# Layer norm, keys and queries of a self-attention drawn into the stage ahead of it, its second half scaled by ScalarE, evacuations placed between the steps of a sort

**Trace summary.** One profiled execution on the slowest core, in us unless ns is written; L12 is line 12 of the kernel. 1 busy time (PEld: TensorE's weight loads), 2 busy tenths in 40 slices (PEclk: granted clock), 3 DMA queues, 4 the chain that ended last, 5 costly groups with the idle time before them and its releaser, 6 DMA issues.

```text
span 880.7 us, 13873 instructions
## 1 busy us (share of the span) xinstructions
PE 794.9 (90%) x5418; PEld 642.8 (73%) x5418; DVE 583.6 (66%) x1104; ACT 384.5 (44%) x718; POOL 288.8 (33%) x245
## 2 busy tenths in 40 slices
PE   6988628888899999996899999997998999999998
PEld 4555317744688888885798988875675698998988
DVE  6554999569687888764465556547775484939381
ACT  3323523324267777751565546552444531304040
POOL 4000880013721211112565646571334232323200
PEclk9999957889999999998999999998999999999999
DMA  9940000094468999927143333200003210101001
GB/s 341 420 179 34 1 0 1 2 395 178 125 259 317 343 343 342 315 54 257 41 172 135 121 119 111 107 1 1 28 3 116 76 47 29 32 38 49 1 1 48
DMA packets 23586, 114.09 MB, mean 130 GB/s; under 512 B 2497, under 2 KB 9953, under 8 KB 11745
## 3 DMA queue, kind: packets, MB, share of 16 engines
q1 hardware_dynamic: 20450, 109.02, 32.8%
q0 software_dynamic: 3072, 4.20, 2.4%
HBM read 107.97 MB, written 5.24 MB: 129 GB/s over the span
## 4 chain that ended last, share of the span: by engine, by line
PE 73%; DVE 18%; ACT 4%; issue 3%; DMA 1%; POOL 0%; DVEq 0%; ACTq 0%; POOLq 0%
PE psum L135 37%; PE psum L1708 6%; PE psum L1410 3%; DVE arena L1114 2%; PE psum L1744 2%; DVE f_hT_hi L2224 2%; PE psum L1754 2%; PE psum L2091 2%; PE psum L686 2%; PE psum L1395 1%; PE psum L1720 1%; DVE arena L1537 1%; DVE arena L1113 1%; DVE arena L1538 1%; PE psum L1683 1%
## 5 line engine op out<-in xcount | busy, mean ns | idle before, releaser
L1510 DVE TENSOR_TENSOR we_lo<-arena,we_hi 128x1024 fp32r<-128x1024 f32 x80 | 96.0, 1218 | 21.7 <-ACT we_hi L1461 21.7
L2185 ACT ACTIVATE arena<-psum,bcol 128x512 f32<-128x512 f32 x64 | 44.0, 689 | 114.4 <-PE psum L135 88.3
L1461 ACT ACTIVATE we_hi<-arena 128x1024 fp32r<-128x1024 f32 x80 | 80.8, 1056 | 0.0
L135 PE MATMUL psum<-f_w_lo,f_hT_hi 128*128 128x256 f32 x256 | 72.4, 283 | 0.0
L135 PE MATMUL psum<-f_w_hi,f_hT_hi 128*128 128x256 f32 x256 | 72.4, 283 | 0.0
L135 PE MATMUL psum<-f_w_hi,f_hT_lo 128*128 128x256 f32 x256 | 72.3, 283 | 0.0
L1635 POOL DMA_INDIRECT acc_rows<-w_even,arena x16 | 26.6, 1662 | 126.1 <-DMA acc_rows<-w_even,arena 97.2
L1708 PE MATMUL psum<-arena 128*128 128x257 f32 x256 | 62.5, 387 | 1.0 <-DVE arena L1927 0.9
L2076 POOL CAST f_w_hi<-arena 128x2048 fp32r<-128x2048 f32 x8 | 16.0, 1996 | 138.1 <-PE psum L135 59.8
L2226 DVE TENSOR_TENSOR f_hT_lo<-arena,f_hT_hi 128x512 fp32r<-128x512 f32 x64 | 57.2, 894 | 2.2
L135 PE MATMUL psum<-we_hi,c_xgT_hi 128*128 128x512 f32 x128 | 53.8, 420 | 3.4 <-DVE c_xgT_lo L1564 3.4
(11 more groups left out here) (295 smaller groups left out, 2161.3 us busy)
## 6 DMA issues: line engine op xcount, KB each, us to landing
arena<-in_ctxT SPq DMA_DIRECT2D x16, 1028.0 KB, 9.0
arena<-in_ctx SPq DMA_DIRECT2D x16, 1024.0 KB
arena<-in_we_g SPq DMA_DIRECT2D x16, 1024.0 KB, 7.8
arena<-in_we_u SPq DMA_DIRECT2D x16, 1024.0 KB, 10.4
arena<-in_we_d SPq DMA_DIRECT2D x16, 1024.0 KB, 4.9
arena<-in_f_w SPq DMA_DIRECT2D x8, 1024.0 KB, 4.9
arena<-in_ctx_last SPq DMA_DIRECT2D x8, 512.0 KB
w_odd<-in_w SPq DMA_DIRECT2D x1, 2048.0 KB, 21.4
```

The source lines that it names most:

```text
L135: r = pe.matmul(o, lhsT[i][at_l], rhs[j][at_r], start=(start and n == 0), stop=(stop and n == 2))
L1461: act.activation(we_part(we_hi[e % 2], i), we_part(we[e % 3], i), ACT.Copy).then_inc(c_whi, 1)
L1510: dve.tensor_tensor(we_part(we_lo[e % 3], i), we_part(we[e % 3], i), we_part(we_hi[e % 2], i).bitcast(F32), ALU.subtract).then_inc(c_wlo, 1)
L2185: act.activation(f_tmp[c % 2], bank[c % 4][:, :], ACT.Gelu, bias=bcol[:, K_BE1 + e * 8 + m:K_BE1 + e * 8 + m + 1]).then_inc(f_gel, 1)
```

**Timings so far.**

| what | value |
|---|---|
| three runs | 882.21 us median, 878.65 to 882.87 |
| the profiled execution | 882.66 us, span 880.7 us, mean granted clock 0.957 |
| busy: PE, PEld, DVE, ACT, POOL | 794.9, 642.8, 583.6, 384.5, 288.8 us |
| last values matmul of stage a (L382) ends | 56.53 us |
| last transposing read of half 0 (L1096) and first sort step (L1113) start | 83.44 and 84.73 us |
| last sort step of half 0 starts, scan (L1121) starts | 108.49, 109.64 us |
| first sort step of half 1, scan start | 122.66, 146.51 us |
| query evacuations of half 1 (L880 x2) in the sort of half 0 | 92.17 us, 1.25 us |
| start to start of the projection's weight loads (L570 x16, half 0) | 0.86 us up to 69 us, 0.43 us behind it |
| values of half 0 (L579, L580), and one projection of a group in stage a (L402, L404) | 75.36 to 79.52 us, and 0.98 us |
| w_odd (weights of stage b) issued at 40.93 us | 1024.0 KB, landed 12.2 us later |

**Reference program.**

```python
x = x + _L0_xattn_ref(_layernorm(x), ctx_1024, W, b)       # stage a
x = x + _L0_attn_ref(_layernorm(x), w_attn, b_attn, ...)   # stage b
x = x + _L0_ffn_ref(_layernorm(x), ...)                    # stage c, then d, e, f
# _L0_xattn_ref(proj_p, proj_q, W, b): softmax attention onto a context of 257 rows
trans_q = einsum('bqh,oh->bqo', proj_q, W) + b
att = softmax(einsum('bph,bqh->bpq', proj_p, trans_q))
out = relu(einsum('bph,oh->bpo', einsum('bpq,bqh->bph', att, proj_q), W) + b)
# _L0_attn_ref(x, ...): 16 heads of 16, causal, 32 tokens
q, k, v = split(x @ w_attn + b_attn, 3)
att = sparsemax(where(causal, q @ k.T / 4, -inf))          # sorts each row of 32 logits
out = (att @ v) @ w_proj + b_proj
```

**Change tried.** The first half's layer norm, its transposes, and its key and query projection are issued from inside the last steps of stage a: the square root behind the last exponential, the scaling behind normalize(6), the transposes behind values(7), and the projection behind turn_att(7), ahead of project(7); VectorE evacuates keys' spread and queries before residual(7). Stage b then begins with the scores of half 0; the second half's layer norm is scaled on ScalarE (x times rstd plus a shift), which also evacuates both zT tiles; the projection of half 1 is split into keys at once and queries after two logits copies. Values evacuations and logits copies of half 0 now stand between sort steps, queries, key spreads and values of half 1 between later ones. The load of w_odd is issued after the rows of group 5. Renamed semaphores, and one removed, are left out of the diff below.

```diff
@@ -153,7 +153,7 @@
         WARM_TURN, WARM_SORTED, WARM_ADDED, WARM_LN, WARM_START = 6, 14, 10, 8, 14
-        LN_BANKS = ((0, 1, 2, 3), (4, 5, 6, 7), (4, 5, 6, 7), (0, 1, 2, 3), (6, 7, 4, 5), (4, 5, 6, 7))
+        LN_BANKS = ((0, 1, 2, 3), (0, 1, 6, 7), (4, 5, 6, 7), (0, 1, 2, 3), (6, 7, 4, 5), (4, 5, 6, 7))
@@ -199,11 +199,19 @@
             dve.wait_ge(ln_turned, 4 * k + 2 * half + 2)
-            dve.tensor_copy(*zT_out(k, 2 * half + 1)).then_inc(ln_zT_dve, 1)
+            dve.tensor_copy(*zT_out(k, 2 * half + 1)).then_inc(ln_zT_odd, 1)
+
+        shift = small[:, 136:140]
...
             dve_variances(dve, 1)
+            if k == 1:
+                dve.wait_ge(ln_std, 4)
+                link(dve, dve.reciprocal(rstd[:, 4:G], std[:, 4:G]))
+                dve.scalar_tensor_tensor(out=shift, in0=mv[:, 4:G, 0], scalar=-1.0, in1=rstd[:, 4:G],
+                                         op0=ALU.mult, op1=ALU.mult).then_inc(ln_shift, 1)
+                return
             dve_zT(dve, k, 0)
@@ -223,13 +231,17 @@
-            if g >= 1:
+            if g >= 1 and (k, g) != (0, 4):
                 dve.wait_ge(added, g)
                 dve_stats(dve, g - 1)
-            if g == 4:
+            if (k, g) == (0, 3):
+                dve.wait_ge(added, 4)
+                link(dve, dve_stats(dve, 3))
+                dve_variances(dve, 0)
+            if g == 4 and k:
                 link(dve, dve.memset(tick[:, :], 0.0))
                 dve_variances(dve, 0)
-            if g == 6:
+            if g == 6 and k:
                 dve_scale(dve, k + 1, 0)
@@ -246,12 +258,12 @@
             act.wait_ge(ln_turned, 4 * k + 2 * half + 1)
-            act.activation(*zT_out(k, 2 * half), ACT.Copy).then_inc(ln_zT_act, 1)
+            act.activation(*zT_out(k, 2 * half), ACT.Copy).then_inc(ln_zT_even, 1)
...
                 act_std(act, k, half)
-                if (k, half) not in ((1, 1), (3, 1)):
+                if (k, half) != (3, 1):
                     act_zT(act, k, half)
@@ -329,6 +341,8 @@
                 sp.dma_start(ringN[s], ctx_v[g].rearrange("p (b k d) -> p b k d", b=BG, k=2)).then_inc(rows_loaded[s], 16)
+                if g == 5:
+                    sp_weights(sp, 1)
                 sp.wait_ge(a_clear, A_CLEAR)
@@ -381,6 +395,9 @@
                           start=False, stop=True, skip_group_check=True).then_inc(a_av, 1)
+                if g == 7:
+                    pe.wait_ge(a_exp, G)
+                    pe_turn_z(pe, 1, 0)
@@ -390,6 +407,11 @@
                 pe.transpose(bank[6][:, P:2 * P], a_att[g % 2][:, P:2 * P], ident).then_inc(a_attturn, 1)
+                if g == 7:
+                    wait_weights(pe, 1)
+                    pe.wait_ge(a_turned, G)
+                    pe_wait_zT(pe, 1, 0)
+                    pe_project_in_b(pe)
@@ -426,6 +448,8 @@
                                accum_out=a_sum[:, g:g + 1]).then_inc(a_exp, 1)
+                if g == 7:
+                    act_std(act, 1, 0)
@@ -442,6 +466,8 @@
                 act.activation(a_attT[g % 2], bank[6][:, 0:D], ACT.Copy).then_inc(a_attturned, 1)
+                if g == 6:
+                    act_zT(act, 1, 0)
@@ -482,6 +508,10 @@
                                   ALU.mult).then_inc(a_norm, 1)
+                if g == 6:
+                    dve_scale(dve, 1, 0)
+                elif g == 7:
+                    dve_zT(dve, 1, 0)
@@ -489,13 +519,15 @@
                 dve_added(dve, 0, g, a_x)
+                if g == 6:
+                    dve_front_b(dve)
...
-            dve.wait_ge(a_b_loaded, 16)
+            dve.wait_ge(bias_raw, 32)
             z_dot_b(0)
@@ -554,27 +586,29 @@
+        VALUE_BANK = (6, 7, 4, 5)
+
         def pe_stage_b(pe):
...
             Kx, Vx, S, qT, pT, yT = Kx_of[1], Vx_of[1], S_of[1], qT_of[1], pT_of[1], yT_of[1]
-            wait_weights(pe, 1)
-
-            def project_in(n):
-
-                for c in range(4):
-                    j, m = 1 - c // 2, c % 2
-                    if n:
-                        pe.wait_ge(q["s_out"], 2 * (c // 2) + 2)
+
+            def project_in(j):
+
+                for m in range(DT):
+                    if j:
+                        pe.wait_ge(q["s_out"], 4)
                         pe.wait_ge(q["sorted"], 2)
                     for kk in range(DT):
-                        i = pe.matmul(bank[c][:, :], w_b(j)[:, kk, m * P:m * P + P],
-                                      zT[:, kk, n * HALF:n * HALF + HALF], start=(kk == 0), stop=(kk == DT - 1))
+                        i = pe.matmul(bank[(4, 2)[j] + m][:, :], w_b(1 - j)[:, kk, m * P:m * P + P],
+                                      zT[:, kk, HALF:T], start=(kk == 0), stop=(kk == DT - 1))
                     i.then_inc(q["proj"], 1)
             def values_in(g):
-                if g >= 4:
+                if g in (2, 3):
+                    pe.wait_ge(q["k_out"], g + 1)
+                elif g >= 4:
                     pe.wait_ge(q["v_out"], g - 3)
-                o = bank[4 + g % 4][:, 0:D]
+                o = bank[VALUE_BANK[g % 4]][:, 0:D]
                 for kk in range(DT):
@@ -659,14 +693,13 @@
-            pe_wait_zT(pe, 1, 0)
-            project_in(0)
+            for g in range(4):
+                scores(g)
             pe_turn_z(pe, 1, 1)
             pe_wait_zT(pe, 1, 1)
+            project_in(0)
             for g in range(4):
                 values_in(g)
-            for g in range(4):
-                scores(g)
             project_in(1)
@@ -816,6 +849,15 @@
+        def pe_project_in_b(pe):
+
+            for c in range(4):
+                j, m = 1 - c // 2, c % 2
+                for kk in range(DT):
+                    i = pe.matmul(bank[(c + 2) % 4][:, :], w_b(j)[:, kk, m * P:m * P + P], zT[:, kk, 0:HALF],
+                                  start=(kk == 0), stop=(kk == DT - 1))
+                i.then_inc(self_sems[1]["proj"], 1)
+
         def act_spread_keys(act, k, m, n, heads=range(HB)):
@@ -850,39 +892,48 @@
                     act.wait_ge(q["proj"], 4 * n + m + 1)
-                    act.activation(kT[:, m, n * HALF:n * HALF + HALF], bank[m][:, :], ACT.Identity,
+                    act.activation(kT[:, m, n * HALF:n * HALF + HALF], bank[(4 if n else 2) + m][:, :], ACT.Identity,
                                    bias=bcol[:, K_BK + m:K_BK + m + 1]).then_inc(q["k_out"], 1)
...
                 act.wait_ge(q["v"], g + 1)
-                act.activation(vrow[:, g, :], bank[4 + g % 4][:, 0:D], ACT.Copy).then_inc(q["v_out"], 1)
+                act.activation(vrow[:, g, :], bank[VALUE_BANK[g % 4]][:, 0:D], ACT.Copy).then_inc(q["v_out"], 1)
...
             keys(0)
+            act_spread_keys(act, 1, 0, 0)
+            act_std(act, 1, 1)
+            act.wait_ge(ln_shift, 1)
+            for g in range(4, G):
+                act.activation(z[:, g, :], x[:, g, :], ACT.Identity, scale=rstd[:, g:g + 1],
+                               bias=shift[:, g - 4:g - 3]).then_inc(ln_z, 1)
             act_zT(act, 1, 1)
-            act_spread_keys(act, 1, 0, 0)
-            for g in range(4):
-                values_in(g)
-            for g in range(4):
-                logits_out(g)
+            act.wait_ge(ln_turned, 8)
+            act.activation(*zT_out(1, 3), ACT.Copy).then_inc(ln_zT_odd, 1)
...
                     keys(1)
-                elif t == 1:
+                elif t in (1, 2):
+                    values_in(2 * t - 2)
+                    values_in(2 * t - 1)
+                elif t in (3, 4):
+                    logits_out(2 * t - 6)
+                    logits_out(2 * t - 5)
+                elif t == 6:
                     for m in range(DT):
...
                                        bias=bq_scaled[:, m:m + 1]).then_inc(q["q_out"], 1)
-                elif t in (2, 3):
-                    act_spread_keys(act, 1, 0, 1, range(2 * (t - 2), 2 * (t - 1)))
-                elif t in (4, 5):
-                    for g in (2 * t - 4, 2 * t - 3):
+                elif t in (7, 8):
+                    act_spread_keys(act, 1, 0, 1, range(2 * (t - 7), 2 * (t - 6)))
+                elif t == 9:
+                    for g in range(4, G):
                         values_in(g)
@@ -1070,22 +1121,21 @@
+        def dve_front_b(dve):
+
+            q = self_sems[1]
+            dve.tensor_scalar(bq_scaled, bcol[:, K_BQ:K_BQ + DT], HD ** -0.5, None, ALU.mult)
+            dve.wait_ge(q["k_out"], 2)
+            dve_spread_keys(dve, 1, 1, 0)
+            for m in range(DT):
+                dve.wait_ge(q["proj"], 3 + m)
+                dve.tensor_scalar(qT_of[1][:, m, 0:HALF], bank[m][:, :], bcol[:, K_BQ + m:K_BQ + m + 1],
+                                  HD ** -0.5, ALU.add, ALU.mult).then_inc(q["q_out"], 1)
+
         def dve_stage_b(dve):
...
-            def queries(n):
-
-                for m in range(DT):
-                    dve.wait_ge(q["proj"], 4 * n + 3 + m)
-                    dve.tensor_scalar(qT[:, m, n * HALF:n * HALF + HALF], bank[2 + m][:, :],
```

(28 more changed lines are left out.)

**Effect.** Run time went down by 0.94%.

Seven executions of the changed kernel took 872.5 us in the median (867.89 to 873.6), beside seven of the kernel before at 880.92 us: a ratio of 0.9906, 95% interval 0.9881 to 0.993. Timed once more later, ten executions took 871.79 us beside 879.07 us for the kernel before, ratio 0.9914 (0.9891 to 0.9937). The change makes the kernel about 0.9% faster, 7 to 8 us, and the forecast was 872.8 us.

The account below looks back on a forecast made before the run. The prediction took VectorE's sort to bound the kernel once it starts. Starting it about 12.3 us earlier, less about 3 us given back, left about 9.4 us net and 872.8 us, range 869.0 to 877.5.

Parts of the forecast that it names:

- The projection at the full clock: Key and query projection before the first sort step: 16 matmuls taking 9.96 us expected at 6.9 us with TensorE continuously busy.
- The table load hidden: Between stage a and the first sort step: the 1.3 us table load leaves the serial chain, hidden behind the last groups.
- The start of the sort: First sort step of half 0: expected near 72.4 us instead of 84.7 us, a gain of about 12.3 us.
- the weight load: End of stage a: w_odd ahead of four context loads takes 2.5 us, of which 0 to 1.5 us may become waiting.
- Given back in the sort: Late sort steps: queries and key spreads between ScalarE's copies charged at 2 us, up to 4 at the low clock.
- From the seam to the end: From the first sort step on: VectorE's sort bounds the kernel, so an earlier sort reaches the end, about 9.4 us net.

**Why the prediction was right.**

The prediction said that VectorE's sort bounds the kernel behind the seam, so an earlier start of the sort reaches the end; that the sort would start 12.3 us earlier, at 72.4 us; and that about 3 us would be given back, leaving 9.4 us and 872.8 us. The measured gain is 8.3 us in the first timing (0.0094 of 881 us) and 7.6 us in the second. That the measured 872.5 us stands so near 872.8 us is partly luck: the forecast took off 9.4 us, 1.1 to 1.8 us too much, from the 882.21 us of three executions of the kernel before, which later medians put at 879 to 881 us.

**Main cause.** Between stage a and the first sort step the kernel ran one engine after another: from the last values matmul of stage a to the first sort step took 28.2 us before and 15.3 us after, and TensorE's idle time in it fell from 5.5 to 0.1 us. Of the 12.9 us, 5.4 are this idle time, 3.1 the projection at the higher clock, and about 4 the values projection. In a second trace of each kernel the stretch took 27.0 and 15.3 us. Putting the layer norm and projection of the first half back behind stage a, with everything else kept, started the sort 7.6 us later and brought the median back to the old one (879.19 us beside 879.23 us), although the sort still started 3.5 us earlier than in the kernel before; why the median shows nothing of these 3.5 us is in part open (below). The second part is the value projection moved under the sort: putting it back ahead of the scores started the sort 4.3 us later and gave 875.55 us. What the second half's layer norm on ScalarE adds or costs was not tried alone.

**The projection at the full clock.** Forecast 6.9 us, measured 6.87 us. With TensorE busy without a break the mean granted clock was 1.00 over the stretch, the level of 2.4 GHz; in the kernel before it was 0.88, and the projection that began behind an idle TensorE took 9.96 us, and 8.80 us in a second trace; from 64 to 68 us, inside it, the clock was 0.50. With the layer norm and projection put back behind stage a it took 9.16 us.

**The table load hidden.** Forecast 1.3 us off the chain; the load of 1.28 us now runs at 53.41 us while TensorE works. The Trainium skill (ScalarE: Activation LUTs, What ACT_TABLE_LOAD costs) gives 1283 ns for the load and about 1380 ns for a drain with it. The trace agrees on the load; of the drain it shows nothing: in the kernel before, the previous activation ended at 58.15 us, the load began at 58.17 us and the square root at 59.46 us. The measurement decides: 1.3 us was the price here.

**The start of the sort.** Forecast 72.4 us, measured 73.62 and 74.27 us in two traces. The step that was a little off is the weight load. The prediction allowed 0 to 1.5 us for 1 MB put ahead of four context loads in a full queue; TensorE waited 0.50 and 0.54 us ahead of the scores of groups 6 and 7, and stage a ended 1.4 to 1.8 us later than before. In two of the runs that kept the early load these waits came to 1.8 and 2.2 us together, above the allowance. With the load put last again both waits vanished and the sort started at 71.73 us, and the weights were still early enough.

**Given back in the sort.** Forecast 2 us, up to 4 at the low clock. Measured 1.4 us in one trace and 0.2 us in the other (sort of half 0: 24.91 us before, 26.31 and 25.14 us after). The mechanism was right, in the first trace: the queries' projection ran at a clock of 0.50 up to about 94 us after TensorE had idled 6.83 us, 6.36 us for eight matmul instructions, and ScalarE, which works in order, stood 0.89 us in front of it with the sort's copy behind, for which VectorE stood 1.23 us. In the second trace the projection took 5.20 us after the same idle time and ScalarE did not wait. With spare matmuls that filled the idle time, the projection took 3.60 us and the sort 25.43 us. The size was put too high: in the second trace VectorE's only waits for copies in the late steps were 0.60 and 0.22 us, beside 0.60 us once in the kernel before, so the other moved copies fitted between the steps.

**From the seam to the end.** Forecast 9.4 us; the traces show 9.7 and 10.1 us at the scan of half 0, 10.6 and 10.1 us at the scan of half 1. The medians show 7 to 8 us. The premise that an earlier sort reaches the end held in the second pair of traces (10.1 us at the scan of half 1, 10.2 us in span), but the medians do not show all of it.

The 14.8 us between the first two profiled executions overstate the gain. Of them 10.6 us are there at the scan of half 1 and 4.2 us come behind it, 3.0 of these within the next 23 us: there, while TensorE ended the attention, the kernel before ran 8 us at a mean clock of 0.60, and the changed kernel at 1.00. The change is not the reason, since a second trace of the kernel before has 1.00 there too and is 10.2 us longer than the changed kernel's second trace. The low clock came back in the run with the layer norm and projection put behind stage a and in the run with the values put ahead of the scores; the ten executions of the latter are two of 872.1 us and eight from 874.9 to 877.1 us, a step of the same size. Both traces of the changed kernel were taken of its fastest execution (867.89 and 868.85 us, medians 872.5 and 871.79), so they do not tell whether its others meet the low clock more often than those of the kernel before, which would close the 2 to 3 us between 10 and 7 to 8. That stays open.

**What to carry to other kernels.**

At a seam between two stages, add up what runs alone there, and look for work of the next stage whose inputs are ready before the last groups of the old one end; woven in, it also spares TensorE the idle time after which the projection here ran in part at half the clock (0.50). Work put between the steps of the engine that bounds the kernel is cheap only while the in-order helper engine never waits: place an evacuation behind its producer's latest end, at the low clock. Moving a load forward in a full DMA queue can delay what stands behind it (here 1 MB cost TensorE 0.9 to 2.2 us of waiting), so move it only if something waits for it. And before a difference between two single traces is explained, it pays to find the stretch where it arises: here two traces of one and the same kernel differed by 3 us in one stretch, at another clock.

**What the runs showed that was not expected.**

GpSimd's 16 copies for the values of half 0 took 11.07 us in the first trace of the changed kernel, where they ended as VectorE's scan began at 99.93 us, and 14.90 us in the second, where the scan (99.41 us) fell among them. First trace, then second (timeline of GpSimd):

```profile
88.96 11.07 POOL L1059 COPY arena<-arena 32x256 f32<-32x256 f32 x16
100.09 3.52 POOL L1090 MEMSET arena<- 128x4096 f32 x1
103.67 9.54 POOL L1059 COPY arena<-arena 32x256 f32<-32x256 f32 x16
```

```profile
89.61 14.90 POOL L1059 COPY arena<-arena 32x256 f32<-32x256 f32 x16
104.57 3.51 POOL L1090 MEMSET arena<- 128x4096 f32 x1
108.14 12.19 POOL L1059 COPY arena<-arena 32x256 f32<-32x256 f32 x16
```

In the first trace GpSimd was done at 113.21 us, as the sort of half 1 began, and that sort took 22.8 us (113.09 to 135.92 us); in the kernel before, where GpSimd worked on to 130.56 us, it took 23.9 us (122.66 to 146.51 us). The second instruction of that sort (128x768) took 0.95 us beside the idle GpSimd and 1.15 us beside its copies. So 1.0 of the 1.2 us that the first trace lost in the sort of half 0 came back in the sort of half 1, for this reason as far as the traces show. The trace with the weights loaded last repeats it (sorts of 26.41 and 22.83 us, copies of 11.18 and 9.54 us); no run tried it by itself. The Trainium skill (GPSIMD Engine Reference, Specifications) says that GpSimd shares its SBUF interfaces with VectorE and that they contend where a VectorE instruction has two SBUF inputs, as the sort's steps and the scan have; the numbers above agree.
